# Two attentions in one kernel: products of two quads placed side by side, and the last product on full tiles of 128 rows

### Which function is being tuned?

```python
# layer 0: 16 heads of 32 features, then an FFN
q = (x @ Wq + bq) heads; k = (ctx @ Wk + bk) heads; v = (ctx @ Wv + bv) heads
attn = softmax(q * SCALE @ k.T) @ v
out = attn @ Wo + bo
h = gelu(layernorm(out) @ W1 + b1)
x = x + out + h @ W2 + b2
# layer 1: one head of 512 features, layer norms on both sides
qn, kvn = layernorm(x), layernorm(ctx)
q, k, v = qn @ Wq.T + bq, kvn @ Wk.T + bk, kvn @ Wv.T + bv
out = x + (softmax(q @ k.T) @ v) @ Wd.T + bd
```

### What was edited?

In the first attention the sums of the first and second quad follow each other on TensorE after the ninth turn, the banks of what lies around them are dealt anew, and ScalarE and VectorE empty the first piece of the far batch's context one operation sooner. In the second attention `final` no longer runs per batch on 100 rows: the sums go into a ring of 512 columns, and each full 128 of them are multiplied, 25 tiles for 32 batches. The probabilities are normalised on VectorE ahead of the turn, since a tile holds rows of two batches; ScalarE's scaling of the result goes, and the addition of x1 moves from GpSimd to VectorE, on 128 rows. The loads of x1 and the stores go by tiles of 128 rows too. The loop over quads of batches is written out for all 32 batches. The diff, cut to its core:

```diff
-            ("v1", 1, 0), ("w0", 0, 3), ("p6", 0, 2), ("q6", 0, 1), ("f3", 2, 0), ("p7", 0, 2),
-            ("q7", 0, 1), ("v2", 1, 3), ("v3", 1, 2), ("w1", 0, 1), ("p8", 0, 3), ("q8", 0, 2),
-            ("f4", 2, 0), ("v4", 1, 1), ("k4", 1, 3), ("p9", 0, 1), ("q9", 0, 0), ("p10", 0, 2),
-            ("q10", 0, 0), ("k5", 1, 1), ("p11", 0, 3), ("q11", 0, 2), ("v5", 1, 0), ("p12", 0, 3),
-            ("q12", 0, 2), ("k6", 1, 0), ("p13", 0, 2), ("q13", 0, 1), ("k7", 1, 3), ("p14", 0, 2),
+            ("v1", 1, 0), ("p6", 0, 2), ("q6", 0, 1), ("f3", 2, 0), ("p7", 0, 2), ("q7", 0, 1),
+            ("v2", 1, 3), ("v3", 1, 2), ("p8", 0, 3), ("q8", 0, 1), ("w0", 0, 0), ("w1", 0, 2),
+            ("f4", 2, 3), ("v4", 1, 1), ("k4", 1, 0), ("p9", 0, 3), ("q9", 0, 2), ("p10", 0, 1),
+            ("q10", 0, 2), ("k5", 1, 3), ("p11", 0, 0), ("q11", 0, 1), ("v5", 1, 2), ("p12", 0, 3),
+            ("q12", 0, 1), ("k6", 1, 0), ("p13", 0, 2), ("q13", 0, 1), ("k7", 1, 3), ("p14", 0, 2),
...
                 score(b, 3)
                 turn(b, 5)
                 rows(nxt, 1)
-                values(b, 0)
...
                 rows(nxt, 3)
+                turn(b, 8)
+                values(b, 0)
                 values(b, 1)
-                turn(b, 8)
                 score(b, 5)
...
                 exp(b, 1)
                 key_hi(nxt, 1)
+                fill_hi(far, 0)
                 turned(b, 0)
-                fill_hi(far, 0)
...
                 value_out(nxt, 1)
-                values_out(b, 0)
...
+                turned(b, 8)
+                values_out(b, 0)
                 values_out(b, 1)
-                turned(b, 8)
...
                 key_lo(nxt, 0)
                 turned(b, 0)
+                fill_lo(far, 0)
                 key_lo(nxt, 1)
-                fill_lo(far, 0)
...
-    bufs.pr, bufs.y = s.sb("b_pr", [N, 2, M]), s.sb("b_y", [N, 2, E])
+    bufs.pr, bufs.out = s.sb("b_pr", [N, 2, M]), s.sb("b_out", [P, 2, E])
...
-    bufs.uT, bufs.pT = s.sb("b_uT", [P, 2, 2, TC * N], F32R), s.sb("b_pT", [P, 2, MT, N])
+    s.sb("b_gap4", [P, 4 * TC * N])
+    bufs.pT = s.sb("b_pT", [P, 2, MT, N])
...
         def all_batches(eng, batch):
-            for slot in range(4):
-                batch(QuadBatch(0, slot), first=slot == 0)
-            with eng.Fori(1, B // 4 - 1) as quad:
-                for slot in range(4):
-                    batch(QuadBatch(quad, slot))
-            for slot in range(4):
-                batch(QuadBatch(B // 4 - 1, slot), last=slot == 3)
+            for n in range(B):
+                batch(QuadBatch(n // 4, n % 4), first=n == 0, last=n == B - 1)
+        def finished(b):
+            return range(N * b.n // P, N * (b.n + 1) // P)
...
-            def add(b):
-                pool.wait_ge(y_ready, b.n + 1)
-                pool.wait_ge(x1_loaded[b.slot], (b.quad + 1) * 16)
-                wait(pool, out_stored[b.par], b.pair * 16)
-                nc.gpsimd.tensor_tensor(out[:, b.par, :], y[:, b.par, :], x1[:, b.slot, :], ALU.add).then_inc(out_ready, 1)
...
             def turn(b):
-                pe.wait_ge(exp_done, b.n + 1)
+                pe.wait_ge(pr_scaled, b.n + 1)
...
             def final(b):
-                pe.wait_ge(b_loaded, 16)
-                pe.wait_ge(uT_lo, b.n + 1)
-                wait(pe, y_ready, b.n)
-                for k in range(TC):
-                    for x, y_ in PASSES:
-                        last = nc.tensor.matmul(ff[0:N, 0:E], uT[:, b.par, x, N * k:N * (k + 1)], bw[:, y_, k, :],
-                                                start=(k, x, y_) == (0, HI, HI), stop=(k, x, y_) == (TC - 1, LO, HI))
-                last.then_inc(final_done, 1)
+                for j in finished(b):
+                    pe.wait_ge(b_loaded, 16)
+                    pe.wait_ge(uT_lo, pieces_through(b))
+                    wait(pe, out_ready, j)
+                    at0 = P * j % URING
+                    for k in range(TC):
+                        for x, y_ in PASSES:
+                            last = nc.tensor.matmul(ff[:, 0:E], uT[:, x, k, at0:at0 + P], bw[:, y_, k, :],
+                                                    start=(k, x, y_) == (0, HI, HI), stop=(k, x, y_) == (TC - 1, LO, HI))
+                    last.then_inc(final_done, 1)
...
             def values_hi(b):
                 act.wait_ge(values_done, b.n + 1)
-                wait(act, final_done, b.n - 1)
-                nc.scalar.activation(uT[:, b.par, HI, :], uu[:, 0:TC * N], ACT.Copy).then_inc(uT_hi, 1)
-            def normalise(b):
-                act.wait_ge(final_done, b.n + 1)
-                act.wait_ge(inv_ready, b.n + 1)
-                wait(act, out_ready, b.n - 1)
-                nc.scalar.activation(y[:, b.par, :], ff[0:N, 0:E], ACT.Copy, scale=inv[:, b.par:b.par + 1]).then_inc(y_ready, 1)
+                if rows_over(b) > 0:
+                    act.wait_ge(final_done, rows_over(b))
+                for n0, at0, width in pieces(b):
+                    nc.scalar.activation(uT[:, HI, :, at0:at0 + width],
+                                         uu[:, 0:TC * N].rearrange("p (k n) -> p k n", n=N)[:, :, n0:n0 + width],
+                                         ACT.Copy).then_inc(uT_hi, 1)
...
-            def inverse(b):
+            def normalise(b):
+                p = slice(b.par, b.par + 1)
                 dve.wait_ge(exp_done, b.n + 1)
-                nc.vector.reciprocal(inv[:, b.par:b.par + 1], sums[:, b.par:b.par + 1]).then_inc(inv_ready, 1)
+                nc.vector.reciprocal(inv[:, p], sums[:, p]).then_inc(inv_ready, 1)
+                dve.wait_ge(inv_ready, b.n + 1)
+                nc.vector.tensor_scalar(pr[:, b.par, :], pr[:, b.par, :], inv[:, p], None, ALU.mult).then_inc(pr_scaled, 1)
+            def output(b):
+                for j in finished(b):
+                    dve.wait_ge(final_done, j + 1)
+                    dve.wait_ge(x1_loaded[j % 4], (j // 4 + 1) * 16)
+                    wait(dve, out_stored[j % 2], j // 2 * 16)
+                    nc.vector.tensor_tensor(out[:, j % 2, :], ff[:, 0:E], x1[:, j % 4, :], ALU.add).then_inc(out_ready, 1)
             def values_lo(b):
-                dve.wait_ge(uT_hi, b.n + 1)
-                nc.vector.tensor_tensor(uT[:, b.par, LO, :], uu[:, 0:TC * N], uT[:, b.par, HI, :].bitcast(F32), ALU.subtract).then_inc(uT_lo, 1)
+                dve.wait_ge(uT_hi, pieces_through(b))
+                for n0, at0, width in pieces(b):
+                    nc.vector.tensor_tensor(uT[:, LO, :, at0:at0 + width],
+                                            uu[:, 0:TC * N].rearrange("p (k n) -> p k n", n=N)[:, :, n0:n0 + width],
+                                            uT[:, HI, :, at0:at0 + width].bitcast(F32), ALU.subtract).then_inc(uT_lo, 1)
...
                     context_stats(nc, dve, d, keep, b.after(3), range(0, TB))
+                normalise(b)
                 if not first:
                     values_lo(b.after(-1))
...
-                inverse(b)
+                if not first:
+                    output(b.after(-1))
...
```

More of the change, by code:

```diff
@@ L1614, in _ @@
             x1_out(GROUPS - 1)
+URING = 4 * P
 def attention1_buffers(nc, s, d, keep):
@@ L1627, in attention1_buffers @@
     xk2 = s.sb("b_xk2", [P, MT, T])
-    bufs.uT, bufs.pT = s.sb("b_uT", [P, 2, 2, TC * N], F32R), s.sb("b_pT", [P, 2, MT, N])
+    s.sb("b_gap4", [P, 4 * TC * N])
+    bufs.pT = s.sb("b_pT", [P, 2, MT, N])
     xk3 = s.sb("b_xk3", [P, MT, T])
-    bufs.out = s.sb("b_out", [N, 2, E])
-    s.sb("b_gap1", [P, 2600])
+    bufs.uT = s.sb("b_uT", [P, 2, TC, URING], F32R)
+    s.sb("b_gap1", [P, 2 * E + 2600 - 2 * TC * URING])
     xT1 = s.sb("b_xT1", [P, 2, TC, M], F32R)
@@ L1638, in attention1_buffers @@
     bufs.bw = s.sb("b_bw", [P, 2, TC, E], F32R)
-    bufs.x1, bufs.cst = s.sb("b_x1", [N, 4, E]), s.sb("b_cst", [N, 4])
+    bufs.x1, bufs.cst = s.sb("b_x1", [P, 4, E]), s.sb("b_cst", [N, 4])
     bufs.xk, bufs.cn, bufs.xT = [keep.xk0, xk1, xk2, xk3], [keep.cn[0], keep.cn[1], cn2, cn3], [xT0, xT1]
@@ L1715, in queries, with x1 @@
                      allow_slow_non_contiguous=True).then_inc(keep.t_loaded[b.slot], 16)
[L1717 to L1720, removed]
+    def x1(self, sp, j):
+        keep = self.keep
+        wait(sp, keep.out_ready, j - 3)
+        sp.dma_start(keep.second.x1[:, j % 4, :], keep.x1_dram[P * j:P * (j + 1), :]).then_inc(keep.x1_loaded[j % 4], 16)
     def ahead(self, sp):
@@ L1732, in ahead @@
         sp.dma_start(keep.second.bw[:].bitcast(F32), keep.B_dram.rearrange("h (c p) n -> p h c n", p=P)).then_inc(keep.b_loaded, 16)
-        for b in first[0:3]:
-            self.x1(sp, b)
+        for j in range(3):
+            self.x1(sp, j)
         load_context1(sp, self.d, self.io, keep, first[3])
@@ L1759, in attention1_phase @@
         nmax, bias, sums, inv = bufs.nmax, bufs.bias, bufs.sums, bufs.inv
-        pr, pT, uT, y, out = bufs.pr, bufs.pT, bufs.uT, bufs.y, bufs.out
```

(83 more changed lines are left out.)

### What did one profiled run look like?

One profiled execution on the slowest core, in us unless ns is written; L12 is line 12 of the kernel. 1 busy time (PEld: TensorE's weight loads), 2 busy tenths in 40 slices (PEclk: granted clock), 3 DMA queues, 4 the chain that ended last, 5 costly groups with the idle time before them and its releaser, 6 DMA issues.

```text
span 2814.6 us, 62041 instructions
## 1 busy us (share of the span) xinstructions
PE 2731.1 (97%) x24324; PEld 2366.8 (84%) x24324; DVE 1636.2 (58%) x3017; ACT 1590.2 (56%) x3438; POOL 289.9 (10%) x365
## 2 busy tenths in 40 slices
PE   8989999999999999999999989999999999799999
PEld 6978888888888888888888868989898989699998
DVE  4146666666666666666666655564646463666664
ACT  2346666666666666666666653433333334477775
POOL 0000000000000000000000000313132322222222
PEclk9999999999999999999999989999999999899999
DMA  6411111111212121212121134341424241755552
GB/s 217 160 56 44 33 39 38 33 44 27 50 26 51 26 51 26 51 26 51 26 51 29 32 82 106 93 111 54 104 60 99 63 95 48 185 153 157 159 159 57
DMA packets 276225, 209.31 MB, mean 74 GB/s; under 512 B 148497, under 2 KB 243089, under 8 KB 275986
## 3 DMA queue, kind: packets, MB, share of 16 engines
q1 hardware_dynamic: 275986, 205.89, 27.5%
HBM read 166.44 MB, written 39.41 MB: 73 GB/s over the span
## 4 chain that ended last, share of the span: by engine, by line
PE 91%; DVE 5%; issue 2%; DMA 1%; ACT 1%; POOL 0%; SPq 0%; POOLq 0%; DVEq 0%; ACTq 0%
PE a_ps L707 14%; PE a_ps L694 14%; PE a_ps L738 11%; PE t_ring L1304 10%; PE t_acc L1310 10%; PE a_ps L725 5%; PE a_ps L756 5%; PE b_sc L1883 4%; PE b_sc L1860 3%; PE a_ps L679 2%; PE t_ring L1285 2%; PE b_ff L1893 2%; PE b_tp L1848 2%; PE q_pq L424 2%; PE t_ring L1356 1%
## 5 line engine op out<-in xcount | busy, mean ns | idle before, releaser
L986 DVE TENSOR_REDUCE a_nmax<-a_ps 100x1 f32<-100x722 f32 x512 | 459.5, 903 | 116.1 <-PE a_ps L725 116.1
L994 DVE COPY a_pT<-a_ps 128x300 f32<-128x300 f32 x512 | 238.9, 467 | 386.0 <-PE a_ps L738 384.9
L863 ACT ACTIVATE a_pr<-a_ps,a_nmax 100x722 f32<-100x722 f32 x512 | 440.0, 860 | 23.5 <-DVE a_nmax L986 18.0
L707 PE MATMUL a_ps<-wv_hl,a_cT 128*128 128x512 f32 (+1 forms) x1728 | 436.7, 400 | 0.0
L738 PE MATMUL a_ps<-ident,a_pr 100*128 100x100 f32 (+1 forms) x3072 | 365.4, 255 | 18.2 <-DVE a_cT L963 14.1
L707 PEld LDWEIGHTS a_ps<-wv_hl,a_cT 128*128 128x128 f32 (+1 forms) x1728 | 304.0, 182 | 71.3 <-issue 0.2
L738 PEld LDWEIGHTS a_ps<-ident,a_pr 100*128 100x128 f32 (+1 forms) x3072 | 287.7, 139 | 87.5 <-issue 75.4
L854 ACT ACTIVATE a_pT<-a_ps 128x300 f32<-128x300 f32 x512 | 215.6, 421 | 198.7 <-PE a_ps L738 192.6
L1304 PE MATMUL t_ring<-t_zT,t_w 128*128 128x320 f32 x1920 | 295.8, 309 | 6.1 <-DVE t_zT L1466 6.1
L1304 PEld LDWEIGHTS t_ring<-t_zT,t_w 128*128 128x128 f32 x1920 | 289.3, 189 | 12.6 <-issue 7.2
L1310 PE MATMUL t_acc<-t_w,t_h_hl 128*128 128x512 f32 x1200 | 285.7, 390 | 0.0
(11 more groups left out here) (155 smaller groups left out, 3785.6 us busy)
## 6 DMA issues: line engine op xcount, KB each, us to landing
cn<-in_ctx_dram SPq DMA_DIRECT2D x48, 960.0 KB
t_w_raw<-in_L_xattn_W_dram SPq DMA_DIRECT2D x96, 256.0 KB, 2.8
b_cn<-in_ctx_dram SPq DMA_DIRECT2D x16, 960.0 KB
folded_queries<-t_wide SPq DMA_DIRECT2D x10, 960.0 KB, 5.6
b_tq<-folded_queries SPq DMA_DIRECT2D x64, 150.0 KB
xn<-in_x_dram SPq DMA_DIRECT2D x8, 800.0 KB
queries<-q_q SPq DMA_DIRECT2D x8, 800.0 KB, 4.5
a_qn<-queries SPq DMA_DIRECT2D x32, 200.0 KB, 5.4
```

The source lines that it names most:

```text
L707: last = nc.tensor.matmul(out[0:rows_of(t), :], cT[b.par][:, x, k, P * t:P * t + rows_of(t)], keep.wv_hl[:, y, k, :], start=(k, x, y) == ( ...
L863: nc.scalar.activation(pr[:, h % 4, :].rearrange("n (c m) -> n c m", c=2), scores(h % 2), ACT.Exp, bias=nmax[:, b.par, h:h + 1], accum_out ...
L986: nc.vector.tensor_reduce(nmax[:, b.par, h:h + 1], scores(h % 2), AX.XY, ALU.max, negate=True).then_inc(max_ready, 1)
L994: nc.vector.tensor_copy(pT[:, (h // 4) % 2, h % 4, 0:TB, :], turned_half(h, 0)[:, 0:AV].rearrange("p (t n) -> p t n", n=N)).then_inc(pT_re ...
```

### How fast was the old version?

| What | Value |
|---|---|
| median of three runs | 2817.05 us |
| the profiled execution: its time, its span | 2816.36 us, 2814.6 us |
| PE busy | 2731.1 us (97%) |
| DVE busy | 1636.2 us (58%) |
| ACT busy | 1590.2 us (56%) |
| POOL busy | 289.9 us (10%) |
| chain that ended last | PE 91%, DVE 5%, issue 2%, DMA 1%, ACT 1% |
| from a score of the second attention to the next, in steady state | 11.6 us |

### Did it help?

The edit hardly moved the run time (+0.24%).

The changed kernel takes 2823.31 us (median of 10 runs, 2821.37 to 2824.58), the kernel before 2816.69 us beside it (10 runs, 2812.98 to 2820.19). The ratio is 1.0024 with a 95% interval of 1.0014 to 1.0034: slower by 6.6 us, where 22 us less were forecast.

The account below looks back on a forecast made before the run. Both attentions were taken as bound by TensorE, so matmul time removed and new TensorE waits count. 12 (piece) + 9 (last product) + 1 (end) = 22 us, giving 2795 us, between 2780 and 2812.

Parts of the forecast that it names:

- the side-by-side products: First attention, first two quads: saved matmul shape changes set against two scores 1.2 us closer, counted as zero.
- The moved piece: First attention: emptying context one operation sooner covers TensorE's 0.47 us wait at a batch's second turn; 12 us gained.
- The last product: Second attention: 25 runs instead of 32 at 2.12 us each, 14.8 us at most, 9 us counted.
- 1 us at the end: End of the second attention: the shorter chain of output gives about 1 us.
- VectorE's load: Second attention: with scaling and addition VectorE works about 9 us of a 9.5 us batch, so 9 us counted.
- The scaling ahead of the turn: Second attention: VectorE's scaling of 722 columns, estimated 1.0 us, ends near 2508.4, just before the turn at 2508.74.
- The strongest rival: Second attention: no 0.3 us margin, instruction waits of 1.2 us in 32 batches; near 2833 us; slower overall 0.09.

### Why was the prediction wrong?

**The main cause, which the prediction missed.** Placing the products of the first two quads side by side makes the change slow. It took 1.17 us of TensorE's work from the place where it covered ScalarE's delay. Right behind that place a transpose of context (the fourth fill) writes the PSUM bank that held the second value tile, and ScalarE copies this tile out only after two exponentials and 0.86 us of splitting the next queries. The fill therefore waits 1.15 us in a batch, 34.8 us in 31 waits over the whole trace, where the kernel before waited for that copy once, for 0.7 us. With this part alone the kernel took 2845.06 us beside 2817.98 us, 27.1 us more than before. With nothing but two bank numbers exchanged in the changed kernel, so that the fill does not follow the value tile, it took 2795.01 us, 28.3 us less than the change. With ScalarE copying the value tile ahead of the queries, it took 2801.13 us, and between 280 and 1640 us of the trace the waits fell from 31.9 us to 10.5 us.

**The step that failed.** The prediction weighed the side-by-side products at zero: some matmul changes saved, against two scores that come 1.2 us closer. This term of zero is the step that failed: it measured +27.1 us. The prediction looked at the right stretch of time and asked only whether the softmax would keep up. It would have: with the two banks exchanged the two scores followed each other in 4.27 us instead of 5.63 us, and from 280 to 1640 us a score waited for an exponential only three times, 1.4 us in all. The prediction did not go through the other operations in the stretch and ask for each who empties its bank, and when. The trace of before had the answer: the copy of the value tile ran from 1005.84 to 1006.43 us, and the fill began at 1006.48 us. In the kernel after, where the fill does wait, it also starts 0.05 us behind the end of the copy, so before it had at most some hundredths of a microsecond to spare, and the change took away 1.17 us of work ahead of it. No row of waits showed this, since the work on TensorE just covered the copy.

**What the two products give where they meet.** From the fifth score of a batch to the sixth, a stretch that gained a product of 1.17 us, the time rose by only 0.90 us (7.38 to 8.28 us), so about 0.27 us is saved per batch. The Trainium skill, TensorEngine Tiling (Array Packing), Key Properties, says that changing the tiling mode drains TensorE. The trace agrees in kind: 96 matmuls on 32 columns in one run took 2.21 us from their start to the next score, two runs of 48 took 1.17 us each, and a turn took 0.61 us ahead of such a run but 0.51 us ahead of a full-width product; no run takes a drain apart from other costs of starting a run. The gain was real, and a quarter of what the wait cost.

**The moved piece: right.** The prediction counted 12 us for the wait of the second turn of a batch for VectorE (0.47 us in each of 27 batches, from 300 us on; over the whole trace it comes 30 times, 14.1 us). With this part alone the kernel took 2804.52 us beside 2817.98 us, 13.5 us less, 0.45 us per batch, and no wait took its place.

**The last product: right in direction, too large.** Of 14.8 us of matmuls removed, the prediction counted 9 us, and 1 us at the end. With the second attention changed alone the kernel took 2812.04 us, 5.9 us less. By the traces some 2 us of it lie at the end: from the last product's first matmul to the end of the span it is 7.3 us before (2807.28 to 2814.6) and 5.4 us after (2814.85 to 2820.3). From the first score of the second attention to the last it is 363.5 us before and 359.9 us after, so some 3.6 us for seven missing products, half a microsecond each. This is the second step that missed: the 9 us. The next fill and the next score do come forward, but a score needs the last piece of context for its last third, and that piece is made behind 1.9 us of normalising on ScalarE and 2 us of statistics on VectorE; both had been covered by the missing product. The score pauses for it 0.62 us, seven times, and the fill ahead of that score waits 0.43 us for VectorE. The prediction took VectorE's load in such a batch for the limit, 9 us of 9.5 us. From the exponential ahead of the missing product to the next one VectorE was busy 8.3 us of 11.0 us: the load was near the forecast, but the order in which ScalarE and VectorE took their work set the distance, and not the sum of VectorE's work. With ScalarE normalising behind the piece instead of ahead of it, the piece's high part came 1.33 us sooner and a pair of batches gained 0.5 us, so ScalarE's order was the first limit and VectorE's the second. In the trace the second attention became 3.4 us shorter by this, 377.7 us against 381.1 to 382.1 us in four traces with the other order; the 2.8 us by which the whole kernel's median fell are not clear of noise.

**The scaling ahead of the turn: right that it fits, wrong in size.** The prediction put the scaling of the probabilities at 1.0 us, from a mean of 0.707 us for 512 columns. It took 0.596 us for 722. That mean was of five operations, drawn up by one of 1.47 us; the median of all 25 is 0.517 us. The Trainium skill, VectorE: DVE Perf Modes, Mode 2×_2P, says that an operation with one tensor source, SBUF to SBUF, runs at two elements per cycle even in float32. The trace fits this: the scaling took 0.83 ns per column and the reduction over as many columns from PSUM 1.26 ns (0.909 us), though the two differ in operation and in source, so this does not show the mode by itself. In steady state the turn never waited for the scaling; it did so once, in the first batch, for 1.6 us.

**The written-out loop: the feared way to a slow end did not come.** The strongest rival named waits for instructions and a missing margin ahead of the turn, and a time near 2833 us. The slower end came from the first attention instead, so the chance of 0.09 for slower stood on another cause. With the second attention changed alone, written-out loop and all, the kernel ran 5.9 us faster. From 2450 to 2790 us of the changed kernel TensorE's waits are all for VectorE, and in its whole second attention 1.7 us in two waits have no releaser in the profile, against 2.8 us in three before. What writing out the loop gives or costs by itself was not measured.

**The sum.** -13.5 us (piece) + 27.1 us (quads) - 5.9 us (second attention) = +7.7 us, and +6.6 us was measured. The traces add up too: from the first score of the first attention to its last it is 1494.2 us before, 15.7 us less with the moved piece alone, 32.2 us more with the products side by side alone, and 16.4 us more with the whole change. What lies around it takes the rest of that away: the first score starts 3.0 us sooner in the trace of the change, the stage between the attentions is some 2 us shorter, and the second attention 5.3 us. Of the 37 us that the exchange of two banks was expected to give back, 28 came: from the fourth score to the fifth a batch takes 1.36 us less, but the turn behind the fifth score now waits for ScalarE, and from the fifth score to the sixth it is 0.30 us more. Left open is why the first score starts between 176 and 183 us in the eight traces, which moves the whole time by a few microseconds. That the kernel with the banks exchanged took just the forecast 2795 us is partly luck: the piece gave 13.5 us where 12 were counted and the second attention 5.9 us where 10 were, which leaves 3.6 us for the products side by side, counted at zero.

### What carries over to other kernels?

Work moved out of the order of the engine that sets the pace is also a cover taken away: list each operation behind the gap, find who releases its buffer and when that release came in the old trace, and price the smallest margin, even where the table of waits shows nothing. Removed work is worth only as much as the next operations can come forward, up to the next piece that another engine makes in its own order: here 0.5 us for a product of 2.12 us. And a change of several parts is measured part by part: here a gain of 13.5 us and one of 5.9 us were hidden under one loss of 27.1 us, which two bank numbers take away.

### What was not expected of the hardware?

- A float32 scaling by a scalar of each partition, SBUF to SBUF, took 0.596 us for 100x722, where another operation, the float32 reduction of as many columns from PSUM, took 0.909 us.
- 96 matmuls of 128x32 by 100 columns took 2.21 us in one run and 2.34 us in two, each run counted from its start to the start of what TensorE did next.
